# Cross-attention and mixture of experts on one core: k and q laid out block-diagonally by SBUF transfers, 512-column score products

## The chip, the cores and the metric

The kernel runs on one core of one Trainium2 chip. The metric is device time in microseconds (us) of the whole program, lower is better; a run's time is the median of several executions. The engines are TensorE (PE in the rows; PEld is its weight load), VectorE (DVE), ScalarE (ACT), GpSimd (POOL) and SyncE (SP), which here only issues transfers. Each engine works its own queue in order and waits on semaphores for the others.

## The reference

There are 32 blocks of 128 tokens with 128 channels, called sequences here, and 32 blocks of 128 context rows with 96 channels. With a layer norm ahead of each half:

```python
x = x + xattn(layernorm(x), ctx)     # 16 heads of 8 channels: q = x Wq + bq, k = ctx Wk + bk, v = ctx Wv + bv
                                     # softmax(clip(q k^T / sqrt(8), -1e4, 1e4)) v, then Wo + bo, per sequence
x = x + ffn(layernorm(x))            # 8 experts (128 -> 512 -> 128, relu), best 2 by softmax(t Wg + bg), weights
                                     # renormalised; rp0 * experts + rp1 * dense, rp = softmax(x Wr + br)
```

All is in float32, and the kernel keeps that accuracy by splitting q and k into a high and a low part in the rounded float32 kind (F32R) that TensorE takes in one pass.

## The kernel before, in words

The attention works through 8 groups of 4 sequences (`body`, groups g = 0 to 7, s = 0 to 3), with a `prologue` ahead and a `tail` behind: the tail runs the dense network, then 72 tiles of routed rows through the experts, and adds the results back. Work on the next group (`PRE`: transposes, q, k, v, the spread k rows `kr0` to `kr3`) and on the group before (`POST`: output projection `wo`, tokens, router logits, ranks, biases) is put into gaps of the group at hand by a table written by hand (`GAPS`, shown in the diff). Each of these products goes through one of two PSUM stage banks in turn, and its bank is free again when ScalarE or VectorE has copied it out (`stage_copied`).

Sixteen heads are four quarters m of four heads j. A head has 8 channels, so its high part, its low part and the high part again (against the other side's parts) fill 24 of 32 rows; head j of a quarter has rows 32 j to 32 j + 31. `k_rows` holds k in that layout for four sequences of a quarter at a time (L798: two 512-column products with selection weights `sel`, high and low). For q the same spread is made per sequence (`rows`, L806: eight products of 128 columns), and ScalarE copies each 32-row stripe j into its own column block of `q_diag` (four casts of 32 x 512, L611); the rest of `q_diag` stays zero, so a product with it keeps the four heads apart.

For every sequence the scores are made twice. First queries by keys, only for the maximum of each row (eight products a unit, two units):

```python
for j in range(4):                                                               # L735, weights q_diag, 128 columns
    mm = pe.matmul(score_bank[:, m % 2, j * P:(j + 1) * P], q_diag[:, s % 2, m, j, :],
                   k_rows[:, par, m, t], start=True, stop=True)
```

VectorE takes the maxima (`take_max`, L1061, 1,024 columns a unit), clips them to a shift in two parts (`shifts`, L1069 to L1074), TensorE turns these (`turn`, L812), and ScalarE casts them into `shift_diag` (four casts of 32 x 128, L611). Then keys by queries (`scoreT`): one product of 512 columns per quarter (L752) and on top of it a second (L754, weights `pick` = -1 in chosen rows) that subtracts the shift. ScalarE takes the exponential (L658), VectorE clamps the result to 1 and a tiny floor (`clamp`, L1086), TensorE multiplies by v with a column of ones (`values`, L765), ScalarE copies, TensorE turns back (`turn_out`, L913), and VectorE divides (`normalise`). The scores of sequence b + 1 are made while b is at its second product. The last product of a group is `bias` (L852), of the group before.

SyncE issues all plain loads: x, the context, the small weights, then w2, the dense second weight and the hidden biases (L361 to L366), the nine w1 parts and the later contexts; in the tail the rows of each expert tile and the final stores. GpSimd makes constants, the norm of the next group's x, and the indirect scatters. The first group has no group before it; there ScalarE and VectorE split w1 into two float16 parts.

## Time and profile before

| what | us |
|---|---|
| median of three runs | 579.91 (579.75 to 580.76) |
| span of the profiled execution, first to last instruction (no other time of it is recorded) | 576.0 |
| TensorE busy in it | 510.9 (89%) |
| ScalarE busy | 377.7 (66%) |
| VectorE busy | 332.6 (58%) |
| GpSimd busy | 198.3 (34%) |

The busy shares are means over the start (about 38 us), the eight groups and the tail. What a part of the loop costs is read from one group. Times in the rows count from the span's start.

### The profile page before, as it was taken

How to read it: one execution, taken by the hardware profiler on the slowest of the kernel's cores; microseconds unless marked ns; L12 is line 12 of the kernel's file. 1: busy time of each engine (PE TensorE's matmuls, PEld its weight loads, DVE VectorE, ACT ScalarE, POOL GpSimd, SP SyncE). 2: the span in 40 equal slices, each digit the busy share in tenths (PEclk: the TensorE clock that was granted, in tenths of full speed). 3: DMA queues.
4: the chain of work that ended last, by engine and by line, in shares of the span. 5: the costliest groups of instructions: out<-in, count | busy, mean ns of one | idle time of the engine just before them, and what ended most of it. 6: DMA issues, size and time to landing. Idle time of an engine off the chain costs nothing.

```text
span 576.0 us, 15928 instructions
## 1 busy us (share of the span) xinstructions
PE 510.9 (89%) x5016; PEld 435.8 (76%) x5017; DVE 332.6 (58%) x989; ACT 377.7 (66%) x950; POOL 198.3 (34%) x225
## 2 busy tenths in 40 slices
PE   4559989999999999899899898799999999999994
PEld 1447766777777777687687675789888888898994
DVE  6327567778767567767767778354233333333327
ACT  2328878778768768758758777466555555555563
POOL 7303004045063054072072060605244445444520
PEclk9959989999989789989979999989999999999998
DMA  5911110001010010010010010103222222222149
GB/s 141 228 50 53 38 56 15 2 24 29 2 51 0 0 39 12 0 38 0 0 37 0 0 38 2 38 2 87 52 65 61 68 65 68 67 61 67 45 150 290
DMA packets 39268, 29.38 MB, mean 51 GB/s; under 512 B 13892, under 2 KB 34066, under 8 KB 39234
## 3 DMA queue, kind: packets, MB, share of 16 engines
q1 hardware_dynamic: 34818, 20.41, 13.3%
q0 software_dynamic: 4416, 8.53, 4.5%
q8 instruction: 20, 0.33, 0.2%
q14 instruction: 14, 0.11, 0.1%
HBM read 17.77 MB, written 11.67 MB: 51 GB/s over the span
## 4 chain that ended last, share of the span: by engine, by line
PE 73%; DVE 9%; ACT 8%; issue 7%; POOL 1%; DMA 1%; ACTq 0%; POOLq 0%; DVEq 0%
PE bank L939 17%; PE bank L927 12%; PE bank L735 9%; PE bank L752 6%; ACT q_diag L611 5%; PE bank L754 5%; PE bank L806 5%; DVE score_max L1061 4%; PE bank L798 2%; PE bank L913 2%; PE bank L789 2%; PE bank L812 2%; PE bank L970 2%; PE bank L794 1%; PE bank L791 1%
## 5 line engine op out<-in xcount | busy, mean ns | idle before, releaser
L691 ACT ACTIVATE v_sb<-bank,b_sb 128x128 f32<-128x128 f32 x416 | 118.5, 368 | 80.2 <-PE bank L927 77.4
L495 POOL DMA_INDIRECT routed_rows<-pay,slot_at x64 | 65.6, 1025 | 195.1 <-DVE slot_at L1213 178.0
L939 PE MATMUL bank<-w_sb,v_sb 128*128 (+1 forms) x832 | 118.7, 286 | 4.7 <-ACT v_sb L691 4.4
L939 PEld LDWEIGHTS bank<-w_sb,v_sb 128*128 128x128 f32 x832 | 101.4, 192 | 9.1 <-issue 6.1
L658 ACT ACTIVATE probs<-bank 128x512 f32<-128x512 f32 x128 | 69.8, 604 | 45.1 <-PE bank L754 44.5
L542 POOL DMA_INDIRECT expert_out<-v_sb,row_sb x72 | 69.9, 970 | 83.6 <-DVE v_sb L1413 81.9
L1061 DVE TENSOR_REDUCE score_max<-bank 128x8 f32<-128x1024 f32 x64 | 78.0, 1219 | 30.8 <-PE bank L735 29.8
L735 PE MATMUL bank<-k_rows,q_diag 128*128 128x128 f32 x512 | 75.1, 293 | 10.3 <-ACT shift_diag L611 4.4
L611 ACT CAST q_diag<-bank 32x512 fp32r<-32x512 f32 x128 | 73.8, 576 | 13.9 <-PE bank L806 10.7
L735 PEld LDWEIGHTS bank<-k_rows,q_diag 128*128 128x128 f32 x512 | 67.6, 206 | 17.9 <-ACT shift_diag L611 8.5
L927 PE MATMUL bank<-tileT,w_part 128*128 128x128 f16 x864 | 63.9, 220 | 6.8 <-issue 6.3
L927 PEld LDWEIGHTS bank<-tileT,w_part 128*128 x864 | 56.5, 98 | 11.7 <-issue 8.8
L752 PE MATMUL bank<-q_diag,k_rows 128*128 128x512 f32 x128 | 61.9, 484 | 1.0 <-ACT shift_diag L611 0.6
L754 PE MATMUL bank<-shift_diag,pick 128*128 128x512 f32 x128 | 55.2, 431 | 0.0
L1086 DVE TENSOR_SCALAR probs<-probs 128x1024 f32<-128x1024 f32 x64 | 44.7, 711 | 16.7 <-ACT probs L658 16.6
L1413 DVE TENSOR_SCALAR v_sb<-bank,row_sb 128x128 f32<-128x128 f32 x72 | 25.3, 351 | 49.3 <-PE bank L939 47.6
L1407 DVE COPY tileT<-bank 128x256 f16<-128x256 f16 x72 | 20.9, 291 | 47.9 <-PE bank L970 47.9
L611 ACT CAST shift_diag<-bank 32x128 fp32r<-32x128 f32 x128 | 32.8, 256 | 15.7 <-PE bank L812 12.7
L765 PE MATMUL bank<-probs,v_sb 128*32 128x128 f32 x1024 | 37.5, 277 | 0.0
L806 PEld LDWEIGHTS bank<-q_part,sel 128*128 128x128 f32 x256 | 33.6, 198 | 2.1 <-ACT k_rows L624 0.4
L752 PEld LDWEIGHTS bank<-q_diag,k_rows 128*128 128x128 f32 x128 | 27.4, 214 | 9.5 <-ACT probs L658 3.3
L806 PE MATMUL bank<-q_part,sel 128*128 128x128 f32 x256 | 34.1, 278 | 0.0
(165 smaller groups left out, 714.0 us busy)
## 6 DMA issues: line engine op xcount, KB each, us to landing
row_sb<-routed_rows SPq DMA_DIRECT2D x72, 65.0 KB, 1.8
w_raw<-in_L_ffn_W_dram SPq DMA_DIRECT2D x8, 256.0 KB, 2.6
k_rows<-expert_out SPq DMA_DIRECT2D x4, 512.0 KB, 8.9
out_dram<-xs SPq DMA_DIRECT2D x8, 256.0 KB, 3.8
ctx_sb<-in_ctx_dram SPq DMA_DIRECT2D x8, 192.0 KB, 2.7
expert_out<-v_sb,row_sb POOLq DMA_INDIRECT x72, 2.3
routed_rows<-pay,slot_at POOLq DMA_INDIRECT x64, 2.4
v_sb<-expert_out SPq DMA_DIRECT2D x2, 512.0 KB, 4.9
```

The costliest lines, as they stand in the source:

```text
L495: pool.indirect_dma_start(rows, bass.IndirectOffsetOnAxis(ap=slot_at[:, par, s, t:t + 1], axis=0), pay[:, par, s, t, :], None, bounds_chec ...
L542: pool.indirect_dma_start(expert_out, bass.IndirectOffsetOnAxis(ap=row_sb[:, j, C + 1:ROW].bitcast(I32), axis=0), y_sb[:, j, :], None, bou ...
L611: act.copy(dst, src).then_inc(copied if j == 3 else diag_copied, 1)
L658: act.activation(probs[:, m, :, :].rearrange("p j t -> p (j t)"), st_bank[m], ACT.Exp)\
L691: act.activation(hid[:, parity(k), c, :], hid_bank[parity(k)][:, c * P:(c + 1) * P], ACT.Relu, bias=bias[:, c:c + 1]).then_inc(relu_done, 1)
L735: mm = pe.matmul(score_bank[:, m % 2, j * P:(j + 1) * P], q_diag[:, s % 2, m, j, :], k_rows[:, par, m, t], start=True, stop=True)
L752: pe.matmul(st_bank[m], k_rows[:, par, m, t], q_diag[:, s % 2, m, :, :].rearrange("p j t -> p (j t)"), start=True, stop=False)
L754: pe.matmul(st_bank[m], pick[:, m, :], shift_diag[:, s % 2, :, :].rearrange("p j t -> p (j t)"), start=False, stop=True).then_inc(st_fille ...
L806: mm = pe.matmul(ps[:, m * P:(m + 1) * P], sel[:, h, m * P:(m + 1) * P], q_part[:, par1, h, s1 * P:(s1 + 1) * P], start=(h == 0), stop=(h ...
L927: mm = pe.matmul(hid_bank[parity(k)][:, c * P:(c + 1) * P], parts[w][:, c * P:(c + 1) * P], xp, start=(i == 0), stop=(i == 2))
L939: mm = pe.matmul(y_bank[parity(k)][:, 0:C], hid[:, parity(k), c, :], w2_e[:, c * C:(c + 1) * C], start=(c == 0), stop=(c == FC - 1))
L1061: dve.tensor_reduce(score_max[:, p, 2 * unit:2 * unit + 2, :], score_bank.rearrange("p m (j t) -> p m j t", j=4), AX.X, ALU.max)\
```

## The change

**Layout.** q is now spread like k, for four sequences at a time (`qr0` to `qr3`, into `q_rows`), and both diagonal forms `q_diag` and `k_diag` are filled from `q_rows` and `k_rows` by SyncE's transfers from SBUF to SBUF, four for k and four for q per sequence, 32 partitions each in pieces of 512 bytes. **Scores.** The first product has `q_rows` as weights and `k_diag` as its 512 columns, one per quarter; VectorE takes a maximum per quarter. **Shift.** ScalarE copies the turned shift (32 rows) into `shiftT`, and one transfer writes it into rows 24 and 25 of `q_diag`, which head 0 leaves free; the same rows of `k_rows` hold -1 (`shift_col`, the bias of the copy), so that one product per quarter subtracts the shift as well. `pick` and `shift_diag` go.

**Orders.** Scores run two sequences ahead, `scoreT` one ahead; s = 4, 5, 6 are sequences 0, 1, 2 of the next group. In a middle group TensorE's order is: ctxT, attT, score(2,0), wo, k, turn 1, values(0,0), score(2,1), kr0, values(0,1), kr2, score(2,2), kr1, turn_out 0, scoreT(1,0), score(2,3), scoreT(1,1), kr3, scoreT(1,2), xT, scoreT(1,3), score(3,0), turn 2, q, values(1,0), v, values(1,1), qr3, scoreT(2,0), score(3,1), qr0, scoreT(2,1), turn_out 1, scoreT(2,2), score(3,2), score(3,3), tokT, qr2, scoreT(2,3), logits, turn 3, values(2,0), qr1, values(2,1), score(4,0), score(4,1), scoreT(3,0), turn_out 2, scoreT(3,1), score(4,2), scoreT(3,2), score(4,3), mixT, scoreT(3,3), turn 4, rank, values(3,0), values(3,1), score(5,0), bias, score(5,1), turn_out 3, scoreT(4,0), scoreT(4,1), score(5,2), scoreT(4,2), score(5,3), scoreT(4,3). VectorE's: take_max(1,2), norm statistics of the next x, clamp(0,0), take_max(1,3), shifts 1, residual wo, take_max(2,0), k low, clamp(0,1), take_max(2,1), statistics of the tokens, take_max(2,2), take_max(2,3), normalise 0, clamp(1,0), shifts 2, token norm, clamp(1,1), q low, v copy, take_max(3,0), token low, take_max(3,1) to (3,3), normalise 1, shifts 3, clamp(2,0), logits, clamp(2,1), choose, take_max(4,0), weigh, take_max(4,1) to (4,3), normalise 2, shifts 4, both clamps of 3, place, take_max(5,0), take_max(5,1), normalise 3, residual bias. On ScalarE `turn_copy` of 1, 2, 3, 4 stands behind exp(0,3), exp(1,2), exp(2,3), exp(3,3). SyncE's order is in the diff.

**Loads.** w2, the dense second weight and the hidden biases are loaded ahead of the last group's transfers on SyncE (`load_ffn`); w1 is loaded by GpSimd, into the memory that later holds the expert rows. `v_sb` has 9 columns per head instead of 32. Several buffers of the tail take over other memory.

```diff
-pick = sb("pick", [P, HG, P], F32R)
+shift_col = sb("shift_col", [P, 1])
...
-v_sb = sb("v_sb", [P, 2, G, H, 32])
+q_rows = sb("q_rows", [P, 2, HG, GT], F32R)
+v_sb = sb("v_sb", [P, 2, G, H, HV])
...
+shift_part = sb("shift_part", [P, 2, P], F32R)
+shiftT = sb("shiftT", [2 * H, 2, P])
...
-shift_diag = sb("shift_diag", [P, 2, 4, P], F32R)
+k_diag = sb("k_diag", [P, 2, HG, 4, P], F32R)
...
-PRE = ["ctxT", "xT", "q", "k", "v", "kr0", "kr1", "kr2", "kr3", "rows2", "rows3", "turn3"]
+PRE = ["ctxT", "xT", "k", "kr0", "kr1", "kr2", "kr3", "q", "qr0", "qr1", "qr2", "qr3", "v"]
 POST = ["attT", "wo", "tokT", "logits", "rank", "mixT", "bias"]
-GAPS = [
-{"a": ["attT"], "b": ["rows0"], "c": ["ctxT"], "e": ["turn0", "wo"]},
-{"a": ["k"], "b": ["rows1"], "c": ["kr0"], "d": ["xT"], "e": ["turn1", "q"]},
-{"a": ["kr1"], "b": ["v", "rows2"], "c": ["tokT"], "d": ["kr3"], "e": ["logits", "turn2"], "f": ["kr2"]},
-{"b": ["mixT", "rows3"], "c": ["rank"], "e": ["turn3"], "f": ["bias"]},
-]
...
-sp.dma_start(w2_sb[:, 0:E * FC * C].rearrange("p (e c d) -> p e c d", e=E, c=FC), w2_v)\
-  .then_inc(ffn_loaded, 16)
-sp.dma_start(w2_sb[:, E * FC * C:].rearrange("p (c d) -> p c d", c=FC), d2_v).then_inc(ffn_loaded, 16)
-with nc.allow_non_contiguous_dma(reason="hidden biases become columns"):
-    sp.dma_start(b1_sb[:, 0:E * FC].rearrange("p (e c) -> p e c", e=E), b1_v).then_inc(ffn_loaded, 16)
-    sp.dma_start(b1_sb[:, E * FC:], d1b_v).then_inc(ffn_loaded, 16)
...
+def load_ffn():
+    for e in range(E):
+        sp.dma_start(w2_sb[:, e * FC * C:(e + 1) * FC * C].rearrange("p (c d) -> p c d", c=FC), w2_v[:, e])\
+          .then_inc(ffn_loaded, 16)
+    sp.dma_start(w2_sb[:, E * FC * C:].rearrange("p (c d) -> p c d", c=FC), d2_v).then_inc(ffn_loaded, 16)
+    with nc.allow_non_contiguous_dma(reason="hidden biases become columns"):
+        sp.dma_start(b1_sb[:, 0:E * FC].rearrange("p (e c) -> p e c", e=E), b1_v).then_inc(ffn_loaded, 16)
+        sp.dma_start(b1_sb[:, E * FC:], d1b_v).then_inc(ffn_loaded, 16)
...
+def k_diagonal(g, s, no):
+    q = Seq(g, s)
+    if not q.there:
...
+        rows_ready(no, "kr")
+    if not (g.static and q.b < 2):
+        hold(sp, score_filled, HG * q.b - HG)
+    for j in range(4):
+        rows_j = slice(32 * j, 32 * j + 32)
+        sp.dma_start(k_diag[rows_j, q.slot, :, j, :].bitcast(F32),
+                     k_rows[rows_j, q.par, :, q.s * P:(q.s + 1) * P].bitcast(F32))\
+          .then_inc(k_placed[q.slot], 16)
...
+def q_diagonal(g, s, no):
+    q = Seq(g, s)
+    if not q.there:
...
+        rows_ready(no, "qr")
+    if not (g.static and q.b < 2):
+        hold(sp, st_filled, HG * q.b - HG)
+    for j in range(4):
+        rows_j = slice(32 * j, 32 * j + (32 if j else 3 * D))
+        sp.dma_start(q_diag[rows_j, q.slot, :, j, :].bitcast(F32),
+                     q_rows[rows_j, q.par, :, q.s * P:(q.s + 1) * P].bitcast(F32))\
+          .then_inc(q_placed[q.slot], 16)
...
+def send_shift(g, s, no):
+    q = Seq(g, s)
+    if not q.there:
+        return
+    at = no[f"turn{s}"]
+    hold(sp, stage_copied[at.bank], at.at + 1)
+    if not (g.static and q.b < 2):
+        hold(sp, st_filled, HG * q.b - HG)
+    sp.dma_start(q_diag[3 * D:3 * D + 2, q.slot, :, :, :].rearrange("p m j t -> p (m j t)").bitcast(F32),
+                 shiftT[:, q.slot, :]).then_inc(shift_placed[q.slot], 16)
...
+def body(g, no, pre, post):
+    if not pre:
+        load_ffn()
+    k_diagonal(g, 3, no)
+    q_diagonal(g, 2, no)
+    send_shift(g, 1, no)
+    send_shift(g, 2, no)
+    q_diagonal(g, 3, no)
+    k_diagonal(g, 4, no)
+    k_diagonal(g, 5, no)
+    send_shift(g, 3, no)
+    q_diagonal(g, 4, no)
+    q_diagonal(g, 5, no)
+    send_shift(g, 4, no)
+    k_diagonal(g, 6, no)
+    if pre:
+        load_ctx(g.plus(3), no)
...
+def load_w1():
+    for e in range(2, E + 1):
+        pool.wait_ge(w1_split, e - 1)
+        pool.dma_start(w1_raw[:, e % 2, :], w1_v[:, e, :] if e < E else d1).then_inc(w1_loaded[e % 2], 16)
...
-    elif name[:4] in ("rows", "turn"):
-        p = (int(name[4]) + (name[:4] == "turn")) % 2
-        for j in range(4):
-            rows_j = slice(32 * j, 32 * j + 32)
-            if name[:4] == "rows":
-                dst, src = q_diag[rows_j, p, :, j, :], ps[rows_j, :].rearrange("p (m t) -> p m t", m=HG)
-            else:
-                dst, src = shift_diag[rows_j, p, j, :], ps[rows_j, 0:P]
-            act.copy(dst, src).then_inc(copied if j == 3 else diag_copied, 1)
...
+    elif name[:2] == "kr":
+        act.activation(k_rows[:, g.par, int(name[2]), :], ps, ACT.Identity, bias=shift_col[:, :])\
+            .then_inc(copied, 1)
+    elif name[:2] == "qr":
+        act.copy(q_rows[:, g.par, int(name[2]), :], ps).then_inc(copied, 1)
...
+def turn_copy(g, s, no):
+    q = Seq(g, s)
+    if not q.there:
+        return
+    at = no[f"turn{s}"]
+    act.wait_ge(stage_filled, at.n + 1)
+    if not (g.static and q.b < 2):
+        act.wait_ge(shift_placed[q.slot], 16 * q.half)
+    act.copy(shiftT[:, q.slot, :], stage_bank[at.bank][0:2 * H, 0:P]).then_inc(stage_copied[at.bank], 1)
...
-def score(b, unit, s, par):
-    t = slice(s * P, (s + 1) * P)
+def score(g, s, m, no):
+    q = Seq(g, s)
+    if not q.there:
+        return
+    if m == 0:
+        pe.wait_ge(k_placed[q.slot], 16 * 4 * (q.half + 1))
+    if q.s == 0 and f"qr{m}" in no and s >= 0:
+        pe.wait_ge(stage_copied[no[f"qr{m}"].bank], no[f"qr{m}"].at + 1)
+    if not (g.static and q.b < 1 and m < 2):
+        pe.wait_ge(max_done, HG * q.b + m - 1)
+    pe.matmul(score_bank[m % 2], q_rows[:, q.par, m, q.s * P:(q.s + 1) * P],
+              k_diag[:, q.slot, m, :, :].rearrange("p j t -> p (j t)"), start=True, stop=True)\
+        .then_inc(score_filled, 1)
+def scoreT(g, s, m):
+    q = Seq(g, s)
+    if not q.there:
+        return
+    if m == 0:
+        pe.wait_ge(q_placed[q.slot], 16 * 4 * (q.half + 1))
+        pe.wait_ge(shift_placed[q.slot], 16 * (q.half + 1))
+    if (m == 0 and not (g.static and q.b < 1)) or m == 3:
+        pe.wait_ge(exp_done, HG * q.b + (m == 3))
+    pe.matmul(st_bank[m], k_rows[:, q.par, m, q.s * P:(q.s + 1) * P],
+              q_diag[:, q.slot, m, :, :].rearrange("p j t -> p (j t)"), start=True, stop=True)\
+        .then_inc(st_filled, 1)
...
-def scoreT(b, m, s, par, waits):
-    t = slice(s * P, (s + 1) * P)
-    if (m == 0 and waits) or m == 3:
-        pe.wait_ge(exp_done, HG * b + (m == 3))
-    pe.matmul(st_bank[m], k_rows[:, par, m, t], q_diag[:, s % 2, m, :, :].rearrange("p j t -> p (j t)"),
-              start=True, stop=False)
-    pe.matmul(st_bank[m], pick[:, m, :], shift_diag[:, s % 2, :, :].rearrange("p j t -> p (j t)"),
-              start=False, stop=True).then_inc(st_filled, 1)
...
+    elif name[1:2] == "r" and name[0] in "kq":
+        m, part, s, first = int(name[2]), k_part if name[0] == "k" else q_part, name[0], 2 * (name[0] == "k")
+        low = no[s]
+        pe.wait_ge(stage_copied[low.bank], low.at + 1)
         for h in range(2):
-            mm = pe.matmul(ps, sel[:, 2 + h, m * P:(m + 1) * P], k_part[:, h, :],
+            mm = pe.matmul(ps, sel[:, first + h, m * P:(m + 1) * P], part[:, h, :],
...
-    elif name[:4] == "rows":
-        s1 = (int(name[4]) + 2) % G
-        par1 = par if s1 < 2 else 1 - par
-        for m in range(HG):
-            for h in range(2):
-                mm = pe.matmul(ps[:, m * P:(m + 1) * P], sel[:, h, m * P:(m + 1) * P],
-                               q_part[:, par1, h, s1 * P:(s1 + 1) * P], start=(h == 0), stop=(h == 1))
-    elif name[:4] == "turn":
...
-made(dve.memset(shift_part[:, :, :, :].bitcast(F32), 0.0))
-made(dve.memset(shift_diag[:, :, :, :].bitcast(F32), 0.0))
-norm(0, 0, xn, xn_ready)
-made(dve.memset(q_diag[:, :, :, :, :].bitcast(F32), 0.0))
+made(dve.memset(shift_part[:, :, :].bitcast(F32), 0.0))
...
-made(dve.tensor_copy(pick[:, :, :], pick_raw[:, :].unsqueeze(2).to_broadcast([P, HG, P])))
+made(dve.memset(k_diag[:, :, :, :, :].bitcast(F32), 0.0))
+made(dve.memset(q_diag[:, :, :, :, :].bitcast(F32), 0.0))
...
-def take_max(b, unit, p):
-    dve.wait_ge(score_filled, 2 * b + unit + 1)
-    dve.tensor_reduce(score_max[:, p, 2 * unit:2 * unit + 2, :],
-                      score_bank.rearrange("p m (j t) -> p m j t", j=4), AX.X, ALU.max)\
-       .then_inc(max_done, 1)
...
+def take_max(g, s, m):
+    q = Seq(g, s)
+    if not q.there:
+        return
+    dve.wait_ge(score_filled, HG * q.b + m + 1)
+    dve.tensor_reduce(score_max[:, q.slot, m, :], score_bank[m % 2].rearrange("p (j t) -> p j t", j=4),
+                      AX.X, ALU.max).then_inc(max_done, 1)
...
```

## Rows read from the trace of the kernel before

**Rows 1.** Busy time of each engine by stretch: busy us, instructions, granted clock, DMA share, GB/s

```profile
245.50:286.80 41.30, 38.74 (x351) 31.12 (x350) 30.16 (x94) 31.34 (x66) 14.87 (x15) 0.96 0.04 13
...
352.00:375.00 23.00, 17.99 (x231) 15.19 (x230) 13.24 (x63) 12.39 (x33) 9.19 (x10) 1.00 0.08 25
```

**Rows 2.** TensorE in time, one group; columns: start us, us, engine, line

```profile
248.41 0.63 PE L754 MATMUL bank<-shift_diag,pick 128*128 128x512 f32 x1
...
250.94 0.40 PE L752 MATMUL bank<-q_diag,k_rows 128*128 128x512 f32 x1
251.17 0.39 PE L754 MATMUL bank<-shift_diag,pick 128*128 128x512 f32 x1
251.40 1.00 PE L806 MATMUL bank<-q_part,sel 128*128 128x128 f32 x8
252.24 1.06 PE L735 MATMUL bank<-k_rows,q_diag 128*128 128x128 f32 x8
253.13 0.61 PE L783 MATMUL bank<-ident,ctx_sb 128*96 128x128 f32 x4
```

**Rows 3.** TensorE in time, the last group from bias to bias

```profile
329.70 1.15 PE L852 MATMUL bank<-b_sb,mixT 9*128 9x128 f32 x8
...
361.24 1.15 PE L852 MATMUL bank<-b_sb,mixT 9*128 9x128 f32 x8
```

**Rows 4.** Groups by line: busy us, mean ns of one, idle before

```profile
L1061 DVE TENSOR_REDUCE score_max<-bank 128x8 f32<-128x1024 f32 x64 | 78.0, 1219 | 30.8 <-PE bank L735 29.8
...
L611 ACT CAST q_diag<-bank 32x512 fp32r<-32x512 f32 x128 | 73.8, 576 | 13.9 <-PE bank L806 10.7
...
L658 ACT ACTIVATE probs<-bank 128x512 f32<-128x512 f32 x128 | 69.8, 604 | 45.1 <-PE bank L754 44.5
...
L1086 DVE TENSOR_SCALAR probs<-probs 128x1024 f32<-128x1024 f32 x64 | 44.7, 711 | 16.7 <-ACT probs L658 16.6
...
L611 ACT CAST shift_diag<-bank 32x128 fp32r<-32x128 f32 x128 | 32.8, 256 | 15.7 <-PE bank L812 12.7
...
L624 ACT CAST k_rows<-bank 128x512 fp32r<-128x512 f32 x32 | 18.8, 589 | 9.4 <-PE bank L798 9.1
...
L1117 DVE TENSOR_TENSOR xs<-bank,xs 128x512 f32 x12 | 8.3, 692 | 5.0 <-PE bank L852 3.0 <-PE bank L820 1.9
```

**Rows 5.** SyncE's issues in time, start of the run

```profile
2.36 0.43 SPq L358 DMA_DIRECT2D qb_col<-in_L_xattn_bq_dram  x1
2.83 0.43 SPq L358 DMA_DIRECT2D wk_sb<-in_L_xattn_Wk_dram  x1
...
8.88 0.85 SPq L360 DMA_DIRECT2D xs<-in_x_dram  x1
10.17 5.01 SPq L361 DMA_DIRECT2D w_sb<-in_L_ffn_W_dram  x1
...
23.36 4.31 SPq L366 DMA_DIRECT2D b_sb<-in_L_ffn_d1b_dram  x1
```

**Rows 6.** Transfers by queue and by issue: KB each, us to landing

```profile
q1 hardware_dynamic: 34818, 20.41, 13.3%
...
row_sb<-routed_rows SPq DMA_DIRECT2D x72, 65.0 KB, 1.8
...
routed_rows<-pad_rows SPq DMA_DIRECT2D x8, 65.0 KB, 2.7
...
qb_col<-in_L_xattn_bq_dram SPq DMA_DIRECT2D x1, 0.5 KB, 2.4
...
b_sb<-in_L_ffn_d1b_dram SPq DMA_DIRECT2D x1, 2.0 KB, 6.1
```

**Rows 7.** Engines in time, start of the run

```profile
8.81 3.47 DVE L1032 MEMSET q_diag<- 128x4096 f32 x1 [0.80 <-issue]
...
20.57 4.25 PE L798 MATMUL bank<-k_part,sel 128*128 128x512 f32 x8
...
41.48 0.73 PE L752 MATMUL bank<-q_diag,k_rows 128*128 128x512 f32 x1
```

## What I expected before the run

> **What bounds the kernel now.** I read the busy times by stretch first, to find a group of the attention loop that stands for the rest. A group of four sequences runs from one bias product to the next; the one at 245.5 takes 41.3 us, and TensorE is busy for 38.7 of them, VectorE for 30.2, ScalarE for 31.3 and GpSimd for 14.9 [rows 1]. So TensorE sets the pace there, and the reader should see that VectorE stands only 8.5 us below it. Then the timeline of TensorE inside that group: at full clock one product of 512 columns starts 0.23 us after the former, while eight products of 128 columns take 0.89 us, that is 0.11 us each [rows 2]. A product of 128 columns costs half of one with four times the columns; its weight load sets the time. Then the costliest groups by line, for ScalarE's and VectorE's prices, and SyncE's issues and the transfers, since the change lays its new work there. After the last group's bias product at 361.24 the dense and expert stage follows [rows 3]; nothing in the change shortens it, so the 576.0 − 361.24 = 214.8 us behind that point are kept.
>
> **The change part by part, per group of four sequences.**
>
> Scores: a sequence has two units, a group eight. Each unit of eight 128-column products, 0.89 us, becomes a pair of 512-column products, 2 × 0.23 = 0.46 [rows 2]: 8 × 0.43 = 3.4 us less on TensorE. The shift product (`pick`, 16 of 0.23) goes: 3.7 less. The q rows, four blocks of 0.84 [rows 2], become `qr0` to `qr3` with two 512-column products each, 4 × 0.46: 1.5 less. TensorE: 38.7 − 8.6 = 30.1 us.
>
> ScalarE loses 16 casts of 0.58 and 16 of 0.26, 13.4 us, and gains four copies of 0.59 and four `turn_copy` that I price as the 32-row cast, 0.26 [rows 4]: 31.3 − 13.4 + 3.4 = 21.3 us.
>
> VectorE reduces 512 columns four times instead of 1,024 twice. Half of 1.22 is 0.61; an add of 512 PSUM columns takes 0.69 [rows 4]; I take the upper, as a fixed part is paid twice: 16 × 0.69 − 8 × 1.22 = +1.3 us (bounds 0 and 1.3). VectorE: 31.5 us. So the bound moves: VectorE 31.5, TensorE 30.1, ScalarE 21.3.
>
> SyncE now issues nine transfers a sequence. An issue holds the queue 0.43 us and the next starts 0.47 after it [rows 5]: 37 × 0.47 = 17.4 us per group, not a bound by itself. No row shows a transfer from SBUF to SBUF. A 65 KB load lands in 1.8 us, a 65 KB store in 2.7, a small one (0.5 KB) in 2.4 [rows 6], all from the start of the issue; a piece of q or k is 64 KB and the shift 16 KB. I take 2.4 and keep 1.8 and 2.7. For the volume: a packet takes 0.133 × 16 × 576 / 34,818 = 35 ns [rows 6]; a group has 4 × 1,024 packets of 512 bytes, 4,096 × 35 ns / 16 = 9.0 us of the engines' time. That is hidden behind the group.
>
> Here a rule speaks against the change. The Trainium skill (DMA: Bandwidth & Descriptors, Why a DMA increments its semaphore by 16 and not by 1) says that a transfer is spread over at most as many engines as divide the slowest dimension of both sides. The shift's destination has two rows, so two engines would carry 16 packets each, an estimate of 16 × 35 ns = 0.6 us instead of 0.1; landing would be 2.9 instead of 2.4, and the sum would grow by about 0.5 us a group, 3.5 in all. No row of before shows it.
>
> **The order.** Walked from a group's first product (t = 0), with exp at 0.60, clamp at 0.71 [rows 4] and the prices above. What matters is each shift's way: `take_max` of the last quarter, `shifts`, `turn` on TensorE, `turn_copy` on ScalarE, `send_shift` on SyncE, then `scoreT`. Sequence 1: copied at 5.5 (ScalarE has exp(0,2), k's high part and exp(0,3) ahead of it), landed 7.9; TensorE gets to its `scoreT` at 8.6. Sequence 2: copied at 12.2 behind exp(1,2), landed 14.6, wanted at 15.1. Sequence 3: its turn stands behind the logits, copied 21.1, landed 23.5, wanted at 23.0, 0.5 late. Sequence 4: copied 28.4, but SyncE is still issuing q_diagonal(5) until 28.7; landed 31.1, wanted 31.7. The diagonals of k and q land 1 to 8 us ahead. Three new waits hold up a queue: SyncE stands at k_diagonal(5) until score(3,3) is made at 17.9, with send_shift(3) and q_diagonal(4) behind it; ScalarE stands at each `turn_copy` with the next exponentials behind it, and with them `clamp` and `values`; TensorE stands at `scoreT` for the shift with all its later products behind it. VectorE has some 1.5 us of waits in this walk, and the group ends at 31.5 + 1.5 = 33.0. So the transfers sit in gaps of about half a microsecond; if they took 1 us longer, each of the four would be on the path. I add 0.3 for sequence 3's spread and 0.7 for the clock: in the group read some products last 0.63 instead of 0.39 us [rows 2], the granted mean is 0.96, which costs (1 − 0.96) × 38.7 = 1.5 us of TensorE [rows 1], and I take half of it as hidden under VectorE. 34.0 us a group; bounds 33.0 and, with transfers at 2.7 plus one wait of 0.9 in each sequence, 37.5.
>
> Start: `scoreT` of sequence 0 begins at 41.48 now [rows 7]. `kr0` is released by the constants. VectorE writes k_diag and q_diag (3.47 each [rows 7]) behind `sel` instead of one of them earlier; but `pick`, `shift_diag` and GpSimd's padding of v_sb go, so kr0 starts about where it does, 20.9 against 20.57 [rows 7]. The four kr take 4.9 with their copies, q with its two halves 3.5, four qr 4.9 with v following: scores at 34. Then the chain of sequence 0: scores and maxima 2.8, shifts, turn and copy 1.9, a landing of 2.4, about 7 us; its four `scoreT` end at 42.7 (40 to 45). That is where the first body of the new order starts. w1 costs VectorE nine splits in this group but it has no former group's work; I take 34.0 too. The w1 loads move to GpSimd, seven of them behind waits for the splits; the next norm of x stands behind the last, which goes out about three quarters into the first group, and `xT` of the second group is wanted 10 us after that group begins. I price that at nothing; if GpSimd were late, `xT` and q would be, by the same amount, once.
>
> Late w2 load: `load_ffn` stands on SyncE ahead of k_diagonal(3), q_diagonal(2) and send_shift(1) of the last group. SyncE gets there 2 us before TensorE does. Now x goes out at 8.88, w2 at 10.17, and the last hidden bias is issued by 23.36 + 4.31 = 27.7 and lands at 23.36 + 6.1 = 29.5 [rows 5, 6]: by their shapes 3,584 pieces of x, 4,608 of 512 bytes of w2 and the dense weight, 4,608 of 4 bytes of the biases, 12,800 in 20.6 us. The 9,216 without x would take 14.8; the queue is free about 2 us before the last has landed, as now, so SyncE goes on at t = 11 (9 to 18). Behind it eight issues, 3.8 us, then the shift: landed at 17.2 instead of 7.9. TensorE and VectorE have nothing else left to do there. From `scoreT`(1) to the bias the walk has 21.3 us, less 5.6 for work on a next group, plus 2.3 for two shift landings that stand bare: 18. Bias at 35 (26 if nothing were blocked, 37 late). Now this last group takes 361.24 − 329.70 = 31.5 [rows 3].
>
> Sum: 42.7 + 7 × 34.0 + 35 + 214.8 = 530.5 us against the profiled span of 576.0, 45.5 less. No time of that execution besides its span is recorded; the runs' median of 579.91 lies 3.9 above it, and I keep that: **534.4 us**.
>
> **The rivals.**
> Gap-free: transfers land in 1.8, and w2 finds room (26 in the last group): 40 + 7 × 33.0 + 26 + 214.8 + 3.9 = 516 to 526. For it: the queue's engines are busy 4% in the group [rows 1]. Against it: the order on SyncE's queue is fixed, and `load_ffn` comes first.
> Shift on the path: every landing is a microsecond late and VectorE waits four times a group: 44 + 7 × 37.5 + 37 + 214.8 + 3.9 = 562, or 548 at 36 a group. For it: margins of 0.5 us in the walk; against it: the landing of 2.4 for a small transfer [rows 6].
> The clock, on the other side: TensorE, no longer full, drops to 1.2 GHz inside the groups. By the sum, 42.7 + 7 × P + 35 + 214.8 + 3.9 passes 579.9 at P = 40.5, so it decides once about a third of the 30.1 us of products run at half speed; at 60% a group takes 48.2 and the whole 634. Against it: the stretch 352 to 375 had TensorE busy for 18.0 of 23.0 us at a granted 1.00, and the full group only 0.96 [rows 1]. The Trainium skill (TensorE: Matmul & The Clock Gate, HAM oscillation) says that idle gaps between bursts put the clock back each time; by that rule this rival would be the likely one, and the trace does not agree for gaps of under a microsecond.
> No effect: what TensorE saves VectorE's queue takes back as waits, 579. Against it: VectorE's 31.5 of 41.3.
>
> **How the numbers follow.** Main forecast 526 to 548: 0.50. Gap-free 516 to 526: 0.18. Shift on the path 548 to 562: 0.17. More of the same, 562 to 578: 0.08. No effect: 0.02. Clock: 0.05. The range 516 to 562 holds 0.85. A change of 0.2%, 1.2 us, is about what a measurement of this kernel can tell from none; faster than that 0.93, within it 0.02, slower 0.05.
>
> **What would show it.** In a middle group: about 34 us from bias to bias, TensorE busy near 30, VectorE near 31.5 and its waits for TensorE short; score products of 512 columns at 0.23; `scoreT` waiting on the shift transfer under 0.5 us each. In the last group a wait of 8 to 10 us on the shift with SyncE in the w2 issues. Wrong if issues on SyncE cost over 0.8 us or land later than 3 us, if the diagonals and not the shift are waited for, or if the granted clock in the groups is under 0.85.

## The result, and the profile after

The changed kernel takes **557.94 us**, median of four runs (555.23 to 561.13), against 579.83 for the kernel before in runs beside it: a ratio of **0.964** (95% interval 0.958 to 0.970), 3.6% faster. The forecast was 534.4 us: the direction and the range held, the main stretch of 526 to 548 did not, and of the 45.5 us that it promised, 21.9 came. The profiled run took 557.53 us with a span of 555.5.

The page of the changed kernel: busy times, then the granted clock in 40 slices, the queue that SyncE issues on (packets, MB, share), and the chain that ended last by engine.

```profile
PE 451.9 (81%) x4312; PEld 347.4 (63%) x4313; DVE 336.2 (61%) x1053; ACT 301.7 (54%) x758; POOL 196.6 (35%) x227
...
PEclk9968989999999999999999568898999999999998
...
q1 hardware_dynamic: 73506, 34.84, 27.0%
...
PE 44%; DVE 19%; issue 16%; POOL 10%; SPq 5%; DMA 3%; ACT 2%; POOLq 0%; DVEq 0%; ACTq 0%
```

TensorE is busy for only 81% of the span, the clock has a dent at slices 23 to 26, and GpSimd, which the prediction walked past, holds 10% of the chain (1% before). Busy time by stretch, columns as in [rows 1]: a middle group, then two stretches of the last one.

```profile
221.21:257.04 35.83, 30.68 (x262) 19.58 (x261) 31.19 (x102) 22.06 (x42) 14.71 (x15) 1.00 0.35 79
...
303.00:316.17 13.17, 0.00 (x0) 0.03 (x1) 0.68 (x3) 0.00 (x0) 1.90 (x3) 0.63 0.69 122
316.17:338.21 22.04, 17.50 (x148) 10.82 (x148) 14.80 (x59) 10.69 (x20) 0.00 (x0) 0.60 0.07 14
```

A group took 41.3 us before, with TensorE busy for 38.7 [rows 1]; it takes 35.8 with TensorE at 30.7, VectorE at 31.2 and ScalarE at 22.1, which are the demands that were forecast (30.1, 31.5, 21.3). Of the 4.6 us between 35.8 and 31.2, only 1.5 were forecast as waits. And in the last group TensorE does nothing for 13.2 us and then works at a granted 0.60. TensorE in time (start, us, engine, line, idle before it):

```profile
22.67 4.01 PE L1006 MATMUL bank<-k_part,sel 128*128 128x512 f32 x8 [12.04 <-DVE k_part L1362]
...
43.60 1.19 PE L931 MATMUL bank<-q_diag,k_rows 128*128 128x512 f32 x2 [1.92 <-DMA q_diag<-shiftT]
...
46.30 0.94 PE L988 MATMUL bank<-ident,ctx_sb 128*96 128x128 f32 x4
...
236.22 0.66 PE L992 MATMUL bank<-ident,xn 128*128 128x128 f32 x4 [0.83 <-POOL xn L620]
...
250.83 0.47 PE L931 MATMUL bank<-q_diag,k_rows 128*128 128x512 f32 x1 [0.40 <-issue]
...
259.63 0.73 PE L931 MATMUL bank<-q_diag,k_rows 128*128 128x512 f32 x2 [0.57 <-DMA q_diag<-shiftT]
...
296.47 0.63 PE L1011 MATMUL bank<-ident,att 128*128 128x128 f32 x4
...
316.17 0.76 PE L931 MATMUL bank<-q_diag,k_rows 128*128 128x512 f32 x1 [13.21 <-issue]
...
338.21 1.15 PE L1046 MATMUL bank<-b_sb,mixT 9*128 9x128 f32 x8
```

The groups by line that answer to [rows 4] (busy us, mean ns of one, idle before):

```profile
L1318 DVE TENSOR_REDUCE score_max<-bank 128x4 f32<-128x512 f32 x128 | 85.9, 685 | 39.0 <-PE bank L916 38.5
...
L714 ACT ACTIVATE k_rows<-bank,shift_col 128x512 fp32r<-128x512 f32 x32 | 22.0, 689 | 21.2 <-PE bank L1006 20.8
```

The maxima cost 685 ns; the k rows, which now add a column of constants, 689 instead of 589. The rows of TensorE cut the span into the prediction's terms. The new order starts at 46.30; its seven bodies end at 296.47, 35.7 us each; the last bias comes 41.7 us later; 217.3 follow. Between the last two biases lie 45.5 us (292.68 to 338.21), where the kernel before had 31.5 [rows 3]. SyncE in time, at the end of a middle group and in the last one:

```profile
253.97 2.77 SPq L435 DMA_DIRECT2D q_diag<-q_rows  x4
257.25 0.69 SPq L448 DMA_DIRECT2D q_diag<-shiftT  x1
...
293.29 2.53 SPq L419 DMA_DIRECT2D k_diag<-k_rows  x4
295.86 5.67 SPq L386 DMA_DIRECT2D w_sb<-in_L_ffn_W_dram  x8
...
303.37 4.69 SPq L391 DMA_DIRECT2D b_sb<-in_L_ffn_d1b_dram  x1
308.15 2.53 SPq L419 DMA_DIRECT2D k_diag<-k_rows  x4
310.79 2.83 SPq L435 DMA_DIRECT2D q_diag<-q_rows  x4
313.77 7.44 SPq L448 DMA_DIRECT2D q_diag<-shiftT  x2
```

From 295.86 to 308.06 SyncE issues w2, d2 and the biases; only then come k_diagonal(3), q_diagonal(2) and the shift that TensorE stands for. An issue from SBUF to SBUF takes 0.63 to 0.70 us, where a small load's took 0.43 and started every 0.47 [rows 5]. The eight loads of w2's parts, which come from memory, take some 0.7 each as well (5.67 us). Last, VectorE and GpSimd in the same stretch of a middle group:

```profile
235.59 1.12 DVE L1343 TENSOR_SCALAR probs<-probs 128x1024 f32<-128x1024 f32 x1
...
238.02 2.07 DVE L1269 TENSOR_SCALAR tok<-xs,ln_mv,ln_rstd 128x128 f32 x4 [0.94 <-POOL ln_rstd L541]
240.01 0.68 DVE L1343 TENSOR_SCALAR probs<-probs 128x1024 f32<-128x1024 f32 x1
```

```profile
231.30 1.05 POOL L590 DMA_INDIRECT routed_rows<-pay,slot_at  x1 [0.30 <-issue]
...
235.13 1.04 POOL L620 TENSOR_TENSOR xn<-xn,ln_rstd 128x512 f32<-128x512 f32 x1
...
236.92 1.06 POOL L541 TENSOR_TENSOR ln_rstd<-ln_eps,half 128x4 f32<-128x4 f32 x1
237.97 1.27 POOL L583 TENSOR_TENSOR xs<-xs,ob_row 128x512 f32 x1
```

GpSimd ends its eight scatters at 232.35; the normalisation of x comes behind them, and the rsqrt for the tokens behind that, so TensorE waits 0.83 us and VectorE 0.94. The two VectorE rows that overlap a GpSimd addition or multiplication are long: a clamp of 1.12 beside one of 0.68, and token norms of 2.07 for four.

### The profile page after: what moved, and what is told of

Its sections match the earlier page's. It is cut to its first block, busy times and chain, and to the rows that moved or that the text cites. A ratio compares the mean times of both kernels' runs of the same rounds, so it can differ in the third digit from the quotient of the medians.

```text
span 555.5 us, 15092 instructions
## 1 busy us (share of the span) xinstructions
PE 451.9 (81%) x4312; PEld 347.4 (63%) x4313; DVE 336.2 (61%) x1053; ACT 301.7 (54%) x758; POOL 196.6 (35%) x227
## 3 DMA queue, kind: packets, MB, share of 16 engines
q1 hardware_dynamic: 73506, 34.84, 27.0%
## 4 chain that ended last, share of the span: by engine, by line
PE 44%; DVE 19%; issue 16%; POOL 10%; SPq 5%; DMA 3%; ACT 2%; POOLq 0%; DVEq 0%; ACTq 0%
PE bank L1185 16%; PE bank L1173 11%; POOL routed_rows L590 6%; DVE score_max L1318 4%; PE bank L1006 3%; PE bank L946 3%; DVE probs L1343 2%; PE bank L916 2%; PE bank L931 2%; POOL ln_rstd L541 2%; PE bank L1218 2%; DVE tok L1269 2%; SPq L435 1%; SPq L419 1%; ACT tokT L719 1%
## 5 line engine op out<-in xcount | busy, mean ns | idle before, releaser
L878 ACT ACTIVATE probs<-bank,b_sb 128x128 f32<-128x128 f32 x416 | 118.9, 369 | 80.0 <-PE bank L1173 77.5
L1185 PE MATMUL bank<-w_sb,probs 128*128 (+1 forms) x832 | 119.7, 288 | 5.4 <-ACT probs L878 5.0
L1318 DVE TENSOR_REDUCE score_max<-bank 128x4 f32<-128x512 f32 x128 | 85.9, 685 | 39.0 <-PE bank L916 38.5
L1185 PEld LDWEIGHTS bank<-w_sb,probs 128*128 128x128 f32 x832 | 102.6, 194 | 9.7 <-issue 6.5
L656 POOL DMA_INDIRECT expert_out<-probs,row_all x72 | 69.9, 970 | 84.8 <-DVE probs L1689 79.3
L1173 PE MATMUL bank<-xn,w_part 128*128 128x128 f16 x864 | 64.2, 221 | 6.4 <-issue 5.7
L1173 PEld LDWEIGHTS bank<-xn,w_part 128*128 x864 | 56.8, 98 | 11.1 <-issue 8.1
L916 PE MATMUL bank<-k_diag,q_rows 128*128 128x512 f32 x128 | 56.4, 460 | 3.5 <-DVE score_max L1318 1.6
L1689 DVE TENSOR_SCALAR probs<-bank,row_all 128x128 f32<-128x128 f32 x72 | 25.3, 351 | 49.1 <-PE bank L1185 46.3
L931 PEld LDWEIGHTS bank<-q_diag,k_rows 128*128 128x128 f32 x128 | 25.6, 207 | 34.8 <-issue 27.2
L946 PE MATMUL bank<-probs,v_sb 128*9 128x128 f32 x1024 | 42.2, 286 | 6.2 <-DVE probs L1343 5.9
L916 PEld LDWEIGHTS bank<-k_diag,q_rows 128*128 128x128 f32 x128 | 25.4, 201 | 18.3 <-issue 7.7
```

The source lines that it names most:

```text
L656: pool.indirect_dma_start(expert_out, bass.IndirectOffsetOnAxis(ap=row_sb[:, j, C + 1:ROW].bitcast(I32), axis=0), y_sb[:, j, :], None, bou ...
L878: act.activation(hid[:, parity(k), c, :], hid_bank[parity(k)][:, c * P:(c + 1) * P], ACT.Relu, bias=bias[:, c:c + 1]).then_inc(relu_done, 1)
L916: pe.matmul(score_bank[m % 2], q_rows[:, q.par, m, q.s * P:(q.s + 1) * P], k_diag[:, q.slot, m, :, :].rearrange("p j t -> p (j t)"), start ...
L931: pe.matmul(st_bank[m], k_rows[:, q.par, m, q.s * P:(q.s + 1) * P], q_diag[:, q.slot, m, :, :].rearrange("p j t -> p (j t)"), start=True, ...
L946: mm = pe.matmul(att_bank[32 * j:32 * j + HV, m * P:(m + 1) * P], v_sb[:, q.par, q.s, 4 * m + j, :], probs[:, m, j, :], start=True, stop=T ...
L1173: mm = pe.matmul(hid_bank[parity(k)][:, c * P:(c + 1) * P], parts[w][:, c * P:(c + 1) * P], xp, start=(i == 0), stop=(i == 2))
```

## Experiments

All edits are to the changed kernel. Ratios are to the kernel before, run beside each on the same chip; the changed kernel's is 0.964. Gains in us are differences of medians from different sets of runs; as the kernel before took 576.1 to 578.7 us beside these runs and 579.8 beside the changed kernel, they can be off by some 4 us, and the ratios are the safer reading.

**1. w2 loaded early.**

```diff
             def prologue(g, no):
                 load_ctx(g.plus(3), no)
+                load_ffn()
                 k_diagonal(g, 4, no)
...
-                if not pre:
-                    load_ffn()
```

> The w2, d2 and b1 loads are issued in the prologue, ahead of the first k_diagonal, instead of at the head of the last group; nothing else differs from the changed kernel (557.9 us). Theory A: the 45.5 us between the last two biases come from SyncE's queue, in which 11.4 us of these issues stand ahead of k_diagonal(3), q_diagonal(2) and two shifts, so that TensorE stands 13.2 us at scoreT(1) and goes on at a granted clock of 0.70. Then this distance falls to 31 to 34 us, and the run to 544 to 547 us. Rival: the last group is held by its own chain (exponentials, shift, transfers) and the wait only changes its name: 554 us or more, distance 42 us or more. Second rival: the early loads push the start back, the end of scoreT(4,3) of the prologue moving from 46.3 to 50 us or later, and give back 4 us or more of what the last group gains.

Measured: 546.57 us, ratio 0.947 (0.941 to 0.953), 11.4 less than the changed kernel. In its profile the last two biases lie at 296.55 and 329.91, 33.4 us apart, and the row that stood for 13.21 us:

```profile
308.30 0.57 PE L930 MATMUL bank<-q_diag,k_rows 128*128 128x512 f32 x1 [1.51 <-issue]
...
323.67 0.77 PE L930 MATMUL bank<-q_diag,k_rows 128*128 128x512 f32 x1 [1.10 <-issue]
```

Theory A holds: of the stand, 1.5 us are left. The start moved by 0.8 us (47.13), so the second rival doesn't. From `scoreT`(1) to the bias it still takes 21.6 us, at a granted 0.68 (22.0 at 0.60 in the changed kernel), where the walk had 18: that part isn't w2's. The five distances between biases ahead of the last are longer here, 36.8 us in the mean instead of 36.0; four of these groups were granted 0.95 or 0.96, where the changed kernel's had 1.00.

**2. The memsets early.**

```diff
+            made(dve.memset(k_diag[:, :, :, :, :].bitcast(F32), 0.0))
             dve.wait_ge(x0_loaded, 16)
...
             made(dve.memset(att_bank, 0.0))
+            made(dve.memset(q_diag[:, :, :, :, :].bitcast(F32), 0.0))
             dve.wait_ge(small_loaded, 16 * SMALL)
```

> The zeroing of k_diag goes to the head of VectorE's list and that of q_diag behind the zeroing of att_bank, both ahead of its wait for the small tensors; the rest is the changed kernel (557.9 us). Theory D: the two memsets (3.47 us each, with 0.80 us ahead of each) stand between the selection matrices and the count of constants that kr0 waits for, and so hold the start: kr0 begins at 14 to 16 us instead of 22.67, the end of scoreT(4,3) comes at 38 to 40 us instead of 46.3, and the run takes 549 to 552 us. Rival: something else (the k or q high part, the load of x, SyncE's transfers) is next in line within 2 us: 556 us or more.

Measured: 552.58 us, ratio 0.958 (0.952 to 0.964). `kr0` begins at 18.36, not at 14 to 16, and the new order at 43.03, 3.3 us earlier. Neither number came out: the memset of q_diag, from 10.76 to 14.23, still stood ahead of the selection matrices. The place was right, as far as the start goes, and my new place for the memsets was half a cure; run 7 has a better one.

**3. The scatters split.**

```diff
                 if post:
                     scatter(g.plus(-1), 1)
                     scatter(g.plus(-1), 0)
+                if more:
+                    rstd(0, g.plus(2))
+                    norm_x(g.plus(2))
+                if post:
                     scatter(g.plus(-1), 3)
                     scatter(g.plus(-1), 2)
```

(helper calls written out; the first two stand at the head of the next group in the changed kernel; `more` is false for the last two groups)

> GpSimd issues the scatters of two sequences, then the rsqrt and the normalisation of the next group, and then the other two sequences' scatters, where the changed kernel (557.9 us) issues all eight scatters first; nothing else differs. Theory C: the eight scatters (1.28 us apart, 221.87 to 232.35 in the group from 221.2 to 257.0) make xn 0.83 us late for xT on TensorE and ln_rstd 0.94 us late for the token normalisation on VectorE in every middle group; without these two the distance between biases falls from 35.8 to 34.0 to 34.9 us, the run to 550 to 554 us. Rival: the group is set by the alternation of VectorE and TensorE over the two score banks, and another wait (shift_part, the tokT copy) takes the place: 35.3 us or more, 555.5 us or more.

Measured: 557.65 us, ratio 0.969 (0.963 to 0.975): nothing. The middle group from 221.40 to 257.04 takes 35.6 us. TensorE no longer waits for xn, but VectorE waits for the rsqrt just as long, and gets the same stall behind it:

```profile
237.97 2.07 DVE L1280 TENSOR_SCALAR tok<-xs,ln_mv,ln_rstd 128x128 f32 x4 [1.17 <-POOL ln_rstd L541]
```

The rival's number came, but this does not show its reason, the alternation over the score banks: the edit left VectorE's wait for the rsqrt in place. What the run shows is that taking away TensorE's wait of 0.83 us alone brings nothing.

**4. shift(4) ahead of q_diagonal(5).**

```diff
                 q_diagonal(g, 4, no)
-                q_diagonal(g, 5, no)
                 send_shift(g, 4, no)
+                q_diagonal(g, 5, no)
                 k_diagonal(g, 6, no)
```

> SyncE sends shift(4) ahead of q_diagonal(5) instead of behind it; nothing else differs from the changed kernel (557.9 us). Theory B: at 0.67 to 0.70 us for each issue, where the prediction took 0.47, the four issues of q_diagonal(5) end at 256.74 while shiftT was copied at 255.57, so that shift(4) leaves 1.5 us late and scoreT(4,0) waits 0.26 to 0.57 us for it in each group: the wait goes, a group loses 0.3 to 0.6 us, and the run takes 554 to 556 us. Rival: scoreT(4) isn't what VectorE waits for at that place, and the gain is under 0.1 us in a group: 557 us or more.

Measured: 567.02 us, ratio 0.984 (0.978 to 0.990): 9 us slower than the changed kernel, which neither theory had. SyncE and then TensorE of this kernel, around the start of a group:

```profile
264.02 0.67 SPq L448 DMA_DIRECT2D q_diag<-shiftT  x1
264.81 3.28 SPq L435 DMA_DIRECT2D q_diag<-q_rows  x4
268.21 5.15 SPq L419 DMA_DIRECT2D k_diag<-k_rows  x8
```

```profile
272.30 0.50 PE L916 MATMUL bank<-k_diag,q_rows 128*128 128x512 f32 x1 [2.53 <-DMA k_diag<-k_rows]
```

SyncE stands for the copied shiftT with q_diagonal(5) and k_diagonal(6) behind it. k_diagonal(6) starts 2.84 us behind the bias of its group (265.37 to 268.21), 1.0 in the changed kernel (257.04 to 258.04), and score(2,0) waits 2.53 us for it: 37.7 us between biases in the mean, where the changed kernel has 36.0. The queue's order is worth more than the wait for the shift.

**5. The rsqrt for the tokens ahead of two scatters.** As in run 3, and:

```diff
+                if pre:
+                    rstd(1, g)
                 if post:
                     scatter(g.plus(-1), 3)
                     scatter(g.plus(-1), 2)
+                if more:
+                    add_bo(g.plus(2))
```

> GpSimd's order in each group: two sequences' scatters, rsqrt and normalisation of the next group, the rsqrt for the token normalisation, the other two sequences' scatters, and the addition of bo last; nothing else differs from the changed kernel (557.9 us). Theory C2: what the run with the split scatters left in place is a wait of 0.94 to 1.17 us of VectorE for ln_rstd and, right behind it, one of the four token normalisations that takes 1.30 us instead of 0.34 because it falls on GpSimd's addition of bo (1.27 us), and in the same way a clamp of 1.12 instead of 0.68 us: about 2 us of VectorE's list in each middle group. Without them the distance between biases falls from 35.8 to 33.8 to 34.5 us and the run to 546 to 552 us. Rival: TensorE's own waits give the time back: 35.3 us or more, 555 us or more.

Measured: 551.13 us, ratio 0.956 (0.949 to 0.963), 6.8 less than the changed kernel: inside the run that C2 named, for half its reason. The token norms take 1.14 us for four and wait for nothing. The distance between biases fell less than forecast, from 36.0 to 35.5 in the mean (34.8 to 36.3), because the addition of bo now falls on the next VectorE instruction with both inputs in SBUF, the write of the tokens' low halves:

```profile
236.87 2.24 DVE L1399 TENSOR_TENSOR pay<-tok,pay 128x1024 f16<-128x1024 f32 x1
```

```profile
236.71 1.31 POOL L583 TENSOR_TENSOR xs<-xs,ob_row 128x512 f32 x1
```

That write takes 1.21 us in the changed kernel (at 242.47). Of the gain, 3.5 us lie behind the last bias (213.8 against 217.3 us), where the edit changes no order: TensorE stands there 1.62 us for ScalarE instead of 4.13, and from 15 to 60 us behind the bias it was granted 1.00 instead of 0.89 and 0.94. I count that part as luck. By the ratios, 0.956 against 0.964, the gain is about 5 us, and the intervals overlap.

**6. k_diagonal(6) first.** SyncE's order at the end of a group becomes q_diagonal(4), k_diagonal(6), shift(4), q_diagonal(5).

> SyncE's order at the end of a group: q_diagonal(4), k_diagonal(6), shift(4), q_diagonal(5), where the changed kernel (557.9 us) has q_diagonal(4), q_diagonal(5), shift(4), k_diagonal(6); nothing else differs. Theory B2: the queue is what counts there. Sending shift(4) ahead of q_diagonal(5) alone made k_diagonal(6) late (TensorE waited 1.9 to 2.5 us for it in each group, 37.5 instead of 35.8 us between biases), since q_diagonal(5) then waited for shiftT. With k_diagonal(6) ahead of both, neither is late: the wait for shift(4) (0.26 to 0.57 us) goes as well, a group takes 35.2 to 35.5 us and the run 553 to 556 us. Rival: the order costs as much at another place, or the wait isn't on the path: 557 us or more.

Measured: 555.23 us, ratio 0.962 (0.955 to 0.969), not to be told from the changed kernel. `scoreT`(4) waits for nothing any more (258.43, 1.78 us behind its bias instead of 2.28 to 2.59), yet the distances between biases are 35.5 to 36.6 us, as in the changed kernel (35.6 to 36.7). So the time lies in the stretch that B2 named but can't be told from no change, and the distances, which B2 had at 35.2 to 35.5, did not fall: the part of the rival by which this wait isn't on the path fits better.

**7. Four edits together.**

```diff
-                if not pre:
-                    load_ffn()
                 send_shift(g, 1, no)
+                if g.static:
+                    load_ffn(g.c)
                 send_shift(g, 2, no)
...
-                        pe.wait_ge(consts_v, V_CONSTS)
+                        pe.wait_ge(consts_v, V_CONSTS - 2)
...
                 low("k", g.plus(1), no)
+                made(dve.memset(k_diag[:, :, :, :, :].bitcast(F32), 0.0))
+                made(dve.memset(q_diag[:, :, :, :, :].bitcast(F32), 0.0))
                 low("q", g.plus(1), no)
```

with the orders of runs 5 and 6; SyncE waits for both memsets ahead of its first k_diagonal, and `load_ffn` issues four loads in group 0, six in group 5 and d1b in group 6.

> Four edits together: the w2, d2, b1 and d1b loads spread over the gap between shift(1) and shift(2) of the first group and of the two groups ahead of the last; the memsets of k_diag and q_diag behind the k low half, so that kr0 doesn't wait for them; GpSimd's order and SyncE's order of the two runs above. The sum of single gains, if they add up: 11.4 us for the loads (measured), 7 to 8 us for the start (kr0 at 14 to 15 us instead of 22.67, the end of scoreT(4,3) at 38 to 39 instead of 46.3), and what the two orders bring (0 to 14): 525 to 539 us. Rival: with the start and the last group repaired, the groups in between take the gain back (lower granted clock, or SyncE late with the shifts where the loads stand): 541 us or more.

Measured: 535.73 us, ratio 0.928 (0.922 to 0.935). The gains add up:

```profile
14.07 4.04 PE L1022 MATMUL bank<-k_part,sel 128*128 128x512 f32 x8 [3.15 <-DVE k_part L1376]
...
39.30 0.72 PE L1004 MATMUL bank<-ident,ctx_sb 128*96 128x128 f32 x4
```

The new order starts at 39.30, 7.0 us earlier; the last two biases lie 32.9 us apart. The middle groups, 35.2 to 36.7 us, still hold the low-half write of 2.25 us.

**8. Transfers in halves.**

```diff
-                for j in range(4):
-                    rows_j = slice(32 * j, 32 * j + 32)
+                for j in [i / 2 for i in range(8)]:
+                    rows_j = slice(int(32 * j), int(32 * j) + 16)
...
```

(the count that score waits for doubles with it)

> Each of the four transfers of k_diagonal is cut into two of 16 partitions; the bytes and the order stay as in the changed kernel (557.9 us), SyncE issues 16 more transfers in a group. Theory B3: the 0.67 us between issues is a price for each issue, whatever it moves: the eight issues of one k_diagonal take 5.0 to 5.5 us instead of 2.53, SyncE's list grows by 10 to 11 us in a group, and since its order is written out the shifts and q_diag come late: 40 us or more between biases, 585 us or more. Rival: the price follows the rows that the transfer covers (0.33 us for a half): 2.5 to 2.9 us for the eight, and the run stays at 556 to 560 us.

Measured: one run of 639.32 us, beside 578.44 for the kernel before.

```profile
234.36 5.09 SPq L420 DMA_DIRECT2D k_diag<-k_rows  x8
```

```profile
185.11:233.54 48.43, 34.59 (x263) 22.78 (x262) 30.18 (x102) 22.32 (x42) 13.83 (x15) 0.82 0.28 59
```

Eight issues of half the rows take 5.09 us, 0.64 each, where four of the whole take 2.53. So the price is one for each issue, not for the rows, and B3 holds. A group of 48.4 us has TensorE busy for 34.6, at a granted 0.82.

**9 and 10. The addition of bo held.** To run 7, GpSimd waits ahead of its last instruction of a group. Run 9 named the wrong group's count:

```diff
                 if more:
+                    if post:
+                        hold(pool, tok_low, g.n)
                     add_bo(g.plus(2))
```

> The kernel with the four edits together (535.7 us), and GpSimd's addition of bo held until VectorE has written the low halves of the tokens; nothing else differs. Theory C3: in that kernel the write of the low halves takes 2.25 us instead of 1.21 in each middle group because it falls on the addition of bo (235.90 to 237.22), and the next matmul scores wait 0.86 us for VectorE. Held, the addition falls on three maxima that read PSUM and delays nothing: the write takes 1.2 us, the mean distance between biases falls from 35.9 to 34.8 to 35.2 us, and the run to 529 to 532 us. Rival: VectorE only waits longer for the logits behind it (0.77 us now, up to 1.8 then), and the run stays at 534 us or more.

Measured: 536.66 us, ratio 0.927 (0.922 to 0.931), as run 7. The addition still ran from 234.68 and the write beside it took 2.27 us; the hold was already met, so the run tells nothing of C3. Run 10 holds for `g.n + 1`:

> The kernel with the four edits together (535.7 us), and GpSimd's addition of bo held until VectorE has written the low halves of the tokens of the group that is then in work; the run before this one held it for the group ahead of that, which was over, so that nothing moved (the write still took 2.27 us, beside an addition from 234.68 to 236.00). Theory C3 and rival as there: the write takes 1.2 us, a group 34.8 to 35.2 us and the run 529 to 532 us; or VectorE only waits longer for the logits behind it, and the run stays at 534 us or more.

Measured: **529.94 us**, ratio **0.916** (0.911 to 0.921). VectorE and GpSimd, and then three middle groups:

```profile
230.06 1.22 DVE L1401 TENSOR_TENSOR pay<-tok,pay 128x1024 f16<-128x1024 f32 x1
```

```profile
231.50 1.28 POOL L586 TENSOR_TENSOR xs<-xs,ob_row 128x512 f32 x1 [1.58 <-DVE pay L1401]
```

```profile
141.94:176.41 34.47, 30.01 (x263) 19.67 (x262) 30.50 (x102) 21.99 (x42) 14.55 (x15) 1.00 0.37 82
176.41:210.53 34.12, 29.68 (x263) 19.63 (x262) 30.29 (x102) 22.11 (x42) 14.94 (x15) 1.00 0.37 83
210.53:244.71 34.18, 29.73 (x263) 19.53 (x262) 30.27 (x102) 21.98 (x42) 14.92 (x15) 1.00 0.58 122
```

C3 holds: one instruction of 1.3 us on an engine that is busy for 41% of a group, moved by a few microseconds, is worth some 6 us of the run (536.66 to 529.94; 5.9 by the ratios). A part may be the clock: two of the five groups between biases in run 9 were granted 0.95 and took 35.7 and 36.0 us, all five of run 10 were granted 1.00. Among groups granted 1.00 the mean falls from 35.1 to 34.3 us. This is the fastest version, 8.4% under the kernel before and 5% under the changed one.

## Why the prediction was off by 23 us

Its terms against the rows, in us:

| term | forecast | changed kernel | run 10 |
|---|---|---|---|
| start of the new order | 42.7 | 46.3 | 39.4 |
| seven bodies | 238.0 | 250.2 | 245.2 |
| last body to its bias | 35 | 41.7 | 29.4 |
| behind the last bias | 214.8 | 217.3 | 216.9 |
| span | 530.5 | 555.5 | 530.9 |
| run minus span | 3.9 | 2.0 | 1.9 |

(The starts are read at the first product of the first body, the ends at the first product of the last one.) The misses are +3.6, +12.2, +6.7, +2.5 and −1.9: together the 23.1 us from 534.4 to 557.5.

**The group, 34.0 against 35.7 (+12.2).** The engines' demands came out within 0.8 us, and 512-column products, maxima (685 ns forecast as 0.69) and `turn_copy` (a median of 255 ns, forecast as 0.26) cost what was said. The step that failed is "VectorE has some 1.5 us of waits in this walk". It has 4.6 (35.83 − 31.19), and 1.6 of its busy time are stalls (2.07 against 1.14 beside the addition, 1.12 and 0.94 against 0.68 beside a multiplication and a scatter). So VectorE's 31.5 came out by luck: without the stalls its demand is 29.6, and run 10 has 30.3. The walk held TensorE, VectorE, ScalarE and SyncE; GpSimd was looked at for the first group alone ("I price that at nothing"). TensorE's waits in the six groups from 79 to 293 (us in total, times, longest) are for VectorE first, and then for the shift:

```profile
PE bank L974 <- DVE shift_part L1333: 8.2, 8, 1.5
PE bank L931 <- issue: 4.7, 9, 0.9
...
PE bank L931 <- DMA q_diag<-shiftT: 2.8, 6, 1.0
PE bank L992 <- POOL xn L620: 2.6, 4, 0.9
```

Six of the nine waits that the second row puts down to "issue" end 2.40 to 2.45 us behind the send of sequence 3's shift, 3.2 us in all, so they belong to the transfer too. VectorE's own waits in the group from 221.2 to 257:

```profile
DVE score_max L1318 <- PE bank L916: 1.7, 3, 0.8
...
DVE tok L1269 <- POOL ln_rstd L541: 0.9, 1, 0.9
...
DVE lg_low L1409 <- PE bank L1028: 0.7, 1, 0.7
```

GpSimd's 14.7 us looked harmless, but with a shorter group its scatters ran into the norms that VectorE waits for, and its additions onto VectorE's instructions. Runs 3, 5 and 10 show which part counts: TensorE's wait for xn alone doesn't, VectorE's wait and stalls do. In run 10 the distances between biases are 34.0 to 35.0 us. That agrees with the forecast's number, not with its parts: VectorE 30.3 busy and 3.9 us of waits, where the walk had 31.5 and 1.5, and 1.0 added for the clock and the late shift. The largest of the waits is still there, the one for TensorE's score products: 11.7 us in run 10's six groups from 73 to 279, 13.5 in the changed kernel's. Why these products come late was not taken apart, so that of the 4.6 us of waits only the part for the rsqrt, 0.9, has a shown cause, and the rest stays open. Nor did the seven bodies come to 238.0: run 10 has 245.2, of which the first takes 37.1 us and the last 36.5.

**SyncE.** "37 × 0.47 = 17.4 us per group" failed by size: 0.63 to 0.70 us each, some 24.4 us of 35.8. Run 8 shows that this is a price for each issue, whether it covers 32 partitions or 16. The forecast's own danger mark, over 0.8 us, wasn't reached, and run 6 shows that in the middle groups the lateness of shift(4) is hidden; run 4 shows how little room the queue has.

**The shift on the path.** This rival priced 548 to 562 us and the measured time lies among them, but its mechanism came only in part. (Its 548 takes the main forecast's start and last group; with the rival's own 44 and 37, 36 us a group give 552.) By volume nothing was lost: the queue moves 73,506 packets instead of 34,818 [rows 6], and the engines of the queue are busy for 0.35 of a group, 12.5 us, 10.9 more than the 0.04 of before [rows 1], against 9.0 forecast; in the six groups from 79 to 293 TensorE waits for a diagonal of k twice, 1.1 us in all, and never for one of q. Landings of 2.4 us were right: sent at 41.18, used at 43.60; sent at 257.25, used at 259.63. Sequence 3's was to be 0.5 us late and was 0.39 to 0.74 (0.40 at 250.83); sequence 4's, forecast in time, was 0.21 to 0.57 late, behind q_diagonal(5) as described. With one of 1.04 these waits come to 6.0 us in the six groups, 1.0 a group, where the rival had a microsecond for each landing. Run 6 takes sequence 4's away without effect on the distances; no run takes sequence 3's away, so what it costs stays open. By the Trainium skill's rule on engines (DMA: Bandwidth & Descriptors, Why a DMA increments its semaphore by 16 and not by 1) I had estimated 2.9 us for it. The trace does not show the extra half microsecond: 2.38 to 2.42 from issue to use.

**The last group, 35 against 41.7 (+6.7).** The mechanism was right: SyncE was to go on 11 us behind the first product and did after 11.6 (308.06 − 296.47); TensorE's stand was put at 8 to 10 us and is 13.2. The eight issues took 5.5 us instead of 3.8, and `scoreT`(1) came at 19.7 instead of 17.2: +2.5. From there to the bias the walk had 18 and the trace has 22.0: +4.0 (35 was rounded from 35.2). Run 1 has 21.6 there with 1.5 us left of the stand, so the walk was too short; where between landings, exponentials and clock those 3.6 us lie was not taken apart. The late load cost 12.1 us of that body (41.7 against 29.6 in run 1), where the prediction's own two cases, 35 and 26, priced it at 9.

**The start, 42.7 against 46.3 (+3.6).** "kr0 starts about where it does, 20.9" was 1.8 us short: VectorE wrote both memsets, from 14.06 to 21.81 with 0.80 us ahead of each [rows 7], behind the selection matrices that GpSimd's constants release. The other 1.8 us lie in the steps from kr0 on (23.6 instead of 21.8). Run 7 shows the whole price of the two memsets: without them ahead, kr0 begins at 14.07.

**Behind the last bias (+2.5).** It was said that nothing there would change. TensorE goes on 16.0 us behind the bias, after a stand of 4.13 us for ScalarE (354.19); ScalarE stands for the token norms, and VectorE, ahead of these, 2.59 us for GpSimd's rsqrt, which comes behind eight scatters. The first of these starts 1.10 us behind the bias (339.31 against 338.21), in the kernel before 0.29 us ahead of it (360.95 against 361.24), and there TensorE goes on 14.6 us behind the bias. So 1.4 us are GpSimd's list again, by the order of the rows and without a run of their own; the other 1.1 stay open.

**The clock.** The rival did not happen: the six groups from 79 to 293 were granted 1.00, with gaps of up to 1.5 us on TensorE. But behind the stand of 13.2 us the next 22 us were granted 0.60, mostly the lower of the two levels, 1.2 GHz, with products 0.43 us apart instead of 0.23 [rows 2]. The Trainium skill (TensorE: Matmul & The Clock Gate, HAM oscillation) has a clock that falls back when TensorE waits for transfers between bursts; for the stand the trace agrees. Short gaps are not settled by these runs: three of run 7's five groups between biases were granted 0.95, and in run 10 TensorE had the lower level, 0.50, from 280.60 to 284.60, with no gap over 0.97 us in the 20 us ahead. What set that off is not shown.

## What to carry to other kernels

When a change relieves the busiest engine, walk the lists of all the others again for a whole group, the quietest included: here GpSimd, busy for 41% of a group, held part of the gain. A list in program order on a queue has a price for each issue and a cost of order; a long block of loads belongs into a gap where the queue stands anyway, not ahead of what an engine waits for. A wait that the trace shows counts only if the engine that sets the pace is behind it: two visible waits were removed here (runs 3 and 6) for nothing that the times could show.

## What the runs showed of the hardware

- Some VectorE instructions take longer while GpSimd runs an addition or multiplication on SBUF. The write of the low halves took 2.24 to 2.27 us beside the addition of bo and 1.22 without it, four token norms 2.07 against 1.14. The Trainium skill (SBUF — State Buffer, Who interferes with whom) says that VectorE with two SBUF inputs, or in a mode that uses both ports, shares a port pair with GpSimd that one instruction holds to its end. The trace agrees: in run 7 the addition runs from 235.90 to 237.22 and the write starts at 236.06, so 1.16 us of the addition are left, and the write's excess is 1.0; in run 10, where the addition runs from 231.50 to 232.78 beside maxima that read PSUM, these took 0.68 us and 1.29 for two, as elsewhere.
- An issue on SyncE from SBUF to SBUF takes 0.63 to 0.70 us, for 32 partitions, for 16, and for a shift of two rows alike; a small load from memory took 0.43 [rows 5]. The way from SBUF to SBUF is not what makes the difference, or not alone: loads of w2's parts took some 0.7 each too (four in 2.73 us in run 7). What does was not tested.
- In run 7 the groups granted 0.95 took 36.7, 36.4 and 36.1 us, those granted 1.00 took 35.2; in run 9 it is 36.0 and 35.7 against 35.1 to 35.2. No run changes the clock alone, so that the clock makes the difference is a reading and not shown.
